# Attention scores per token across heads: operand layout, product split and key eviction

**Trace summary.** The page is one execution under the profiler, slowest core; times in us unless marked ns, Lnnn a source line. Parts: engine busy times, 40 slices in busy tenths (PEclk is TensorE's granted clock), DMA queues, the critical chain, the costliest instruction groups (busy, mean ns, idle before and its releaser), DMA issues.

```text
span 1469.6 us, 43511 instructions; the slowest of 8 cores (1460.7 to 1469.6 us)
## 1 busy us (share of the span) xinstructions
PE 1378.1 (94%) x15363; PEld 965.6 (66%) x15363; DVE 834.4 (57%) x1374; ACT 707.3 (48%) x1258; POOL 858.0 (58%) x558
## 2 busy tenths in 40 slices
PE   3489999999999999999999999999987789999998
PEld 2367777777777777777777777777764445555444
DVE  4256666666665666766666666666678423333333
ACT  2245566656565566566566555555533222222221
POOL 8345666656656656666556555565541256666665
PEclk9689999999999999999999999999998799999999
DMA  9946787777787877877777745444346799999997
GB/s 165 162 116 130 166 190 172 172 174 173 165 181 165 188 168 167 191 170 172 178 168 168 171 136 150 125 139 117 102 132 183 265 241 187 184 183 184 185 170 131
DMA packets 295388, 245.72 MB, mean 167 GB/s; under 512 B 223086, under 2 KB 228206, under 8 KB 295184
## 3 DMA queue, kind: packets, MB, share of 16 engines
q1 hardware_dynamic: 195824, 170.04, 40.3%
q0 software_dynamic: 96992, 72.90, 34.6%
q10 hardware_dynamic: 2368, 0.01, 0.1%
HBM read 133.01 MB, written 121.14 MB: 173 GB/s over the span
## 4 chain that ended last, share of the span: by engine, by line
PE 70%; DVE 12%; issue 7%; DMA 5%; ACT 3%; POOL 1%; DVEq 0%; ACTq 0%; SPq 0%; POOLq 0%
PE DB L527 13%; PE SB L600 10%; PE DB L583 8%; PE DB L766 8%; PE SB L766 5%; PE AVB L630 4%; PE DB L538 4%; PE DB L562 4%; PE TB L509 3%; DVE VST L985 3%; PE AVB L766 2%; DMA WupV<-Wup 2%; ACT xnT L803 2%; PE DB L572 2%; DVE NM L964 2%
## 5 line engine op out<-in xcount | busy, mean ns | idle before, releaser
L283 POOL TENSOR_TENSOR P<-P,R 128x512 bf16<-128x512 bf16 x128 | 134.3, 1049 | 450.4 <-DVE R L975 450.4
L527 PE MATMUL DB<-xnT,WqS 128*128 128x256 bf16 x2048 | 247.0, 275 | 9.4 <-DMA WqS<-Wq 6.8
L583 PE MATMUL DB<-WoutS,OST 128*128 128x512 bf16 x1024 | 248.9, 387 | 1.3 <-ACT OST L853 0.8
L527 PEld LDWEIGHTS DB<-xnT,WqS 128*128 128x128 bf16 x2048 | 196.5, 99 | 36.1 <-issue 12.8
L600 PE MATMUL SB<-Kx,Qx 68*64 68x64 bf16 x2048 | 204.7, 370 | 0.0
L600 PEld LDWEIGHTS SB<-Kx,Qx 68*64 68x64 bf16 x2048 | 179.3, 267 | 24.5 <-issue 16.1
L949 DVE TENSOR_TENSOR Qx<-DB,bqc 128x512 bf16<-128x512 f32 x128 | 88.5, 691 | 167.2 <-PE DB L527 166.7
L583 PEld LDWEIGHTS DB<-WoutS,OST 128*128 128x128 bf16 x1024 | 99.0, 100 | 112.2 <-issue 10.8
L289 POOL TENSOR_TENSOR X<-X,XN 128x1024 f32<-128x1024 f32 x64 | 166.7, 2604 | 0.0
L366 POOL DMA_INDIRECT out<-Rr,idx x71 | 113.1, 1593 | 91.1 <-DVE Rr L1152 49.9
L277 POOL TENSOR_TENSOR LO<-XN,HI 128x1024 bf16<-128x1024 f32 x64 | 146.2, 2285 | 22.4 <-ACT HI L797 22.1
(11 more groups left out here) (144 smaller groups left out, 2174.1 us busy)
## 6 DMA issues: line engine op xcount, KB each, us to landing
X<-x SPq DMA_DIRECT2D x32, 1024.0 KB, 7.3
out<-X SPq DMA_DIRECT2D x64, 512.0 KB, 4.9
xh<-HI SPq DMA_DIRECT2D x64, 256.0 KB, 3.6
vrow<-VST SPq DMA_DIRECT2D x64, 256.0 KB, 3.3
V<-vrow SPq DMA_DIRECT2D x128, 128.0 KB, 3.7
WXS<-ew POOLq DMA_DIRECT2D x64, 256.0 KB, 5.3
WeT<-WXS SPq DMA_DIRECT2D x64, 256.0 KB, 4.4
WeS<-WeT SPq DMA_DIRECT2D x64, 256.0 KB
```

The lines of the kernel that those rows point to most:

```text
L283: g.tensor_tensor(p3, p3, r3, ALU.mult).then_inc(s_scl, 1)
L527: last = t.matmul(db[:, (c % 2)*TT:(c % 2)*TT+TT], WqS[:, kc*D+c*128:kc*D+(c+1)*128], xnT[i % 2][:, kc*TT:(kc+1)*TT], start=(kc == 0), sto ...
L583: last = t.matmul(db[:, :], OST[i % 2][:, c*TT+h*128:c*TT+(h+1)*128], WoutS[:, c*D+half*512:c*D+half*512+512], start=(c == 0), stop=(c == 7))
```

**Timings so far.**

- time, median of 3 runs: 1483.33 us (1474.88 to 1488.67)
- profiled execution, its own time: 1471.24 us
- its span, slowest core: 1469.6 us (cores 1460.7 to 1469.6)
- PE busy, of the span: 1378.1 us (94%)
- DVE busy: 834.4 us (57%)
- ACT busy: 707.3 us (48%)
- POOL busy: 858.0 us (58%)
- one tile, from a V eviction in the chain of waits to the same one a tile later: 33.8 us
- chain that ended last: PE 70%, DVE 12%, issue 7%, DMA 5%, ACT 3%
- of it the scores (PE SB L600): 10%

**Computes.**

```python
B, T, H, Dh = 16, 4096, 16, 64                   # D = 1024; a core has 8192 tokens
xn = layernorm(x)
q = rope(xn @ Wq + bq)                           # (B, T, H, Dh)
k, v = split((xn @ Wdown + bdown) @ Wup + bup)   # per head 2*Dh
k = rope(k)
att = einsum('bthd,btgd->bthg', q, k) / sqrt(64) # heads against heads, inside ONE token
out = einsum('bthg,btgd->bthd', softmax(att), v) @ Wout + bout
e = argmax(xn @ gate_w.T)                        # one of 8 experts
x = x + out + xn + xn @ expert_w[e].T
```

**Change tried.** The score operands are laid out by (parity, group, head pair, token) in place of (parity, head pair, token, group), masks included. A product of 64 query rows becomes two of 32, one for each parity, each written to its own quarter of the output partitions. The keys are evicted by VectorE in place of ScalarE, in runs of 4 elements, with the plain bias; the factor 1/8 moves into the exponential. The rows of P change their order inside a group, so V is loaded with its rows in (head, token) order, 16 loads a tile in place of 4. (Left out: the scaled key bias and its semaphore, and the counts of the waits on the V loads.)

```diff
@@ -213,11 +212,11 @@
         return m if k >= 3 and m < 64 else None
 
 
-    def q_cols(b, grp):
-        return Qx[b][0:68, :].rearrange("p (x g) -> p g x", g=64)[:, grp]
+    def q_cols(b, par, grp):
+        return Qx[b][0:68, par*2048+grp*32:par*2048+grp*32+32]
 
     def k_cols(b, grp):
-        return Kx[b][0:68, :].rearrange("p (o c t g) -> p g t o c", o=2, c=8, t=4)[:, grp]
+        return Kx[b][0:68, :].rearrange("p (o g x) -> p g o x", o=2, g=64)[:, grp]
 
 
 
@@ -307,9 +306,9 @@
                             wup[kc, :, 1, par]).then_inc(s_wuv, 16)
         g.wait_ge(s_c, 2)
         g.affine_select(out=mkQ, in_=mkQ, compare_op=ALU.not_equal, fill=0.0,
-                        base=0, pattern=[[0, 8], [-1, 4], [0, 64]], channel_multiplier=1)
+                        base=0, pattern=[[0, 512], [-1, 4]], channel_multiplier=1)
         g.affine_select(out=mkK, in_=mkK, compare_op=ALU.not_equal, fill=1.0,
-                        base=0, pattern=[[0, 8], [-1, 4], [0, 64]], channel_multiplier=1).then_inc(s_mk, 1)
+                        base=0, pattern=[[0, 512], [-1, 4]], channel_multiplier=1).then_inc(s_mk, 1)
         g.dma_start(WoutS[:, :].rearrange("p (k f) -> p k f", k=8),
                     Wout_d.rearrange("(k p) f -> p k f", p=128)).then_inc(s_wo, 16)
         for h in range(2):
@@ -469,9 +468,10 @@
                     if i >= 2:
                         sy.wait_ge(s_av, 4*(i-1))
                     for o in range(2):
-                        sy.dma_start(V8[b][o][o*64:o*64+64, h*1024:(h+1)*1024].rearrange("p (g d) -> p g d", d=64),
-                                     v_d[b, h*128:(h+1)*128, :].rearrange(
-                                         "(g o t) (q d) -> o (t q) g d", o=2, t=4, d=64)[o]).then_inc(s_v8[h], 16)
+                        for t4 in range(4):
+                            sy.dma_start(V8[b][o][o*64+t4:o*64+64:4, h*1024:(h+1)*1024].rearrange("p (g d) -> p g d", d=64),
+                                         v_d[b, h*128:(h+1)*128, :].rearrange(
+                                             "(g o t) (q d) -> o t q g d", o=2, t=4, d=64)[o, t4]).then_inc(s_v8[h], 16)
             if k == NT - 1:
                 sy.wait_ge(s_dense, U["V3", k] + 1)
                 load_we(2)
@@ -597,8 +597,11 @@
                 for o in range(2):
                     for a2 in range(2):
                         grp = q*16 + blk*4 + a2*2 + o
-                        last = t.matmul(SB[n % 2][a2*64:a2*64+64, blk*128+o*64:blk*128+o*64+64],
-                                        q_cols(i % 2, grp), k_cols(i % 2, grp), start=True, stop=True)
+                        for par in range(2):
+                            rows = a2*64 + par*32
+                            last = t.matmul(SB[n % 2][rows:rows+32, blk*128+o*64:blk*128+o*64+64],
+                                            q_cols(i % 2, par, grp), k_cols(i % 2, grp), start=True, stop=True,
+                                            tile_position=(0, rows))
             last.then_inc(s_smm, 1)
 
         def p_transposes(n):
@@ -856,7 +845,7 @@
             a.wait_ge(s_sub, n + 1)
             if n >= 3:
                 a.wait_ge(s_pt, n - 2)
-            a.activation(Pb[n % 3][:, :], SB[n % 2][:, :], AF.Exp).then_inc(s_exp, 1)
+            a.activation(Pb[n % 3][:, :], SB[n % 2][:, :], AF.Exp, scale=0.125).then_inc(s_exp, 1)
 
         def pt_evac(n):
             a.wait_ge(s_pt, n + 1)
@@ -882,22 +871,14 @@
                     we_evac(we_piece(k, s - 1))
                 if p and s == 0:
                     lat_evac(k)
-                if p and s == 3:
-                    k_evac(k, 3)
                 if s % 2 == 0 and 0 <= n < NQ:
                     exp(n)
-                if p and s == 2:
-                    k_evac(k, 1)
                 if s % 2 == 0 and 0 <= n - 1 < NQ:
                     pt_evac(n - 1)
                 if s % 2 == 1 and 0 <= n - 1 < NQ:
                     av_evac(n - 1)
                 if p and s == 0:
                     gate_evac(k)
-                if p and s == 1:
-                    k_evac(k, 0)
-                if p and s == 2:
-                    k_evac(k, 2)
                 if k + 1 < NT and s in (1, 3):
                     rstd(k + 1, s//2)
                 if k + 1 < NT and s in (2, 4):
@@ -943,9 +924,21 @@
             v.wait_ge(s_dense, u + 1)
             if i >= 2 and j == 0:
                 v.wait_ge(s_smm, 4*(i-1))
-            dst = Qx[i % 2][:, 0:2048].rearrange("p (c t g) -> p c t g", c=8, t=4)[:, 2*j:2*j+2]
-            src = DB[u % 3][:, :].rearrange("p (c g t) -> p c t g", c=2, t=4)
-            bias = bqc[:, 2*j:2*j+2].unsqueeze(2).unsqueeze(3).broadcast_to([128, 2, 4, 64])
+            dst = Qx[i % 2][:, 0:2048].rearrange("p (g c t) -> p c g t", c=8, t=4)[:, 2*j:2*j+2]
+            src = DB[u % 3][:, :].rearrange("p (c g t) -> p c g t", c=2, t=4)
+            bias = bqc[:, 2*j:2*j+2].unsqueeze(2).unsqueeze(3).broadcast_to([128, 2, 64, 4])
+            v.tensor_tensor(dst, src, bias, ALU.add).then_inc(s_df[u % 3], 1)
+
+        def k_evac(i, j):
+            u = U["K" + str(j), i]
+            v.wait_ge(s_dense, u + 1)
+            if i >= 2 and j == 0:
+                v.wait_ge(s_smm, 4*(i-1))
+            if i < 2 and j == 0:
+                v.wait_ge(s_mkst, 96)
+            dst = Kx[i % 2][:, 0:2048].rearrange("p (g c t) -> p c g t", c=8, t=4)[:, 2*j:2*j+2]
+            src = DB[u % 3][:, :].rearrange("p (c g t) -> p c g t", c=2, t=4)
+            bias = bkr[:, 2*j:2*j+2].unsqueeze(2).unsqueeze(3).broadcast_to([128, 2, 64, 4])
             v.tensor_tensor(dst, src, bias, ALU.add).then_inc(s_df[u % 3], 1)
 
         def w_evac(i, j):
@@ -1098,13 +1091,14 @@
         v.wait_ge(s_gt, 1)
         v.tensor_tensor(GWl, GW, GWh, ALU.subtract).then_inc(s_gt, 1)
         v.wait_ge(s_bias, 64)
-        v.tensor_scalar(bk8[:, :], bkr[:, :], 0.125, None, ALU.mult).then_inc(s_bk8, 1)
         for k in range(NT + 2):
             p, w = k < NT, 0 <= k - 2 < NT
             for s in range(8):
                 n = 4*(k-1) + s//2
                 if s % 2 == 0 and 0 <= n < NQ:
                     row_max(n)
+                if p and s == 2:
+                    k_evac(k, 1)
                 if p and s < 4:
                     q_evac(k, s)
                 if k == NT - 1 and s == 3:
@@ -1118,6 +1112,8 @@
                     w_evac(k - 2, s - 5)
                 if s % 2 == 0 and 0 <= n < NQ:
                     p_sum(n)
+                if p and s in (1, 2, 3):
+                    k_evac(k, (0, 2, 3)[s - 1])
                 if p and s in (3, 5):
                     v_evac(k, s - 3)
                 if k + 1 < NT and s in (1, 3):
```

More of the change, by code:

```diff
@@ L151, in build_core @@
     bkr = s1("bkr", [128, 8], F32)
-    bk8 = s1("bk8", [128, 8], F32)
     bdc = s1("bdc", [128, 2], F32)
@@ L186, in build_core @@
     s_wo = sem("wout_loaded"); s_bias = sem("bias_loaded"); s_gf = sem("gate_loaded"); s_brow = sem("bout_rows_loaded"); s_bv = sem("v_bias_rows_loaded")
-    s_bk8 = sem("bk8_done"); s_gt = sem("gate_split"); s_gtt = sem("gate_transposed"); s_gte = sem("gate_T_evacuated"); s_x = [sem(f"x_loaded{r}") for r in range(XR)]
+    s_gt = sem("gate_split"); s_gtt = sem("gate_transposed"); s_gte = sem("gate_T_evacuated"); s_x = [sem(f"x_loaded{r}") for r in range(XR)]
     s_bn = sem("bn_done"); s_mv = sem("mean_var_done"); s_lv = sem("ln_var_done"); s_rs = sem("rstd_done"); s_xn = sem("xn_done"); s_xa = sem("x_plus_xn"); s_xs = sem("xsum_done")
@@ L460, in sp @@
                     if i >= 2:
-                        sy.wait_ge(s_v8[h], 32*(i-1))
+                        sy.wait_ge(s_v8[h], 128*(i-1))
                     sy.dma_start(v_d[b, h*128:(h+1)*128, :], VST[h][:, :]).then_inc(s_vst[h], 16)
@@ L617, in av @@
             if q % 2 == 0:
-                t.wait_ge(s_v8[q//2], 32*(i+1))
+                t.wait_ge(s_v8[q//2], 128*(i+1))
             if n == 0:
@@ L823, in gate_evac @@
             a.copy(SC[:, 32*i:32*i+32], DB[u % 3][:, 0:32]).then_inc(s_df[u % 3], 1)
[L825 to L837, removed]
         def numbers(b):
```

**After the run.** Slower: a run takes 3.4% more time than it did.

The changed kernel took 1527.86 us (median of 5 runs) against 1475.53 us of the kernel before on the same chip: a ratio of 1.0337 (95% interval 1.0275 to 1.0398), slower. Most of the loss lies in the first stage: between the two profiled executions (spans 1469.6 and 1525.2 us) the last query matmul moves from 1101.1 to 1148.8 us, 47.7 of 55.6 us. The other 8 us come behind it.

What follows compares the result with a forecast made beforehand. The prediction took TensorE to bound the kernel: 87 us saved on the score products, 29 us given back to TensorE's waits, net minus 58 us, 1425 us; 8 in 10 between 1385 and 1462 us.

Steps and rivals of the forecast that it cites:

- The step that failed: SyncE's queue: 12 more V loads a tile, about 0.84 us of issue each, some 10 us, fit into its slack.
- The size of the gain: TensorE's score units: 0.95 us each in place of 1.63, 0.68 us less, 87 us over 128 units.
- The bound from the AV unit: Score products on TensorE: AV moves 32 columns in 21 ns, so a pair takes 21 to 42 ns, likeliest 30.
- The given-back term: TensorE waiting on banks and normalised rows, as key evictions crowd VectorE's first half: 0.9 us a tile, 29 us.
- The strongest other way: Score pairs floor near 50 ns, VectorE adds 1 us a tile: about 1515 us; slower by over 1% had 0.06.

**Why the prediction was wrong.**

**The step that failed.** The prediction priced the 12 added V loads at some 10 us of SyncE's queue a tile and said that they "fit into its slack". They do not, and this is the main cause: the changed kernel takes 1527.9 us, with V loaded by the 4 loads a tile of before and nothing else altered 1427.1 us. (Whether their number or their form, each on every fourth partition, counts more was not tried.) The price was near (the loads took 8.2 us more; the prediction read it from one pair of loads); the slack was not counted, and it could have been. From 300 to 1000 us of the kernel before, SyncE waited 218 us for other engines, 10.4 us a tile. Its waits for its own transfers to land, 253 us, aren't slack for these loads, which don't stand between a transfer and the wait for it. 10.4 less 8.2 leaves 2.2 us in a tile of 33.5 us; but the forecast itself shortened the tile to 31 us and so took 2.5 us of the same slack.

**What no term of the sum held.** Once the queue has no slack, its issues bunch. The 1 MB load of x and 768 KB of stores of expert pieces came right ahead of the move of the queries' odd half, which landed after 7.8 us in place of 3.6. The keys' move, and the key mask that a tile's first score unit waits for, were issued only behind it. Moving the load of x behind the key mask, all 16 V loads kept, gave 1440.6 us. That saves two things at once, the late landing and SyncE's wait for the earlier store of the rows, and no run parts them; in the last tiles, without the stores, the changed kernel's round was 32.1 us where it had been 36.5 (313.3 to 897.6 us, 16 rounds). The Trainium skill says on its page "DMA: Bandwidth & Descriptors", section "Queues, rings and completion order", that SyncE's transfers share one ring on each of the 16 DMA engines and are consumed in ring order; the later landings agree with that.

**What TensorE paid.** Per tile of 35.8 us, it waited 3.1 us for the key mask (60.2 us in 19.5 tiles). Behind a long wait it ran its latent unit in up to 3.6 us in place of 1.92, in one tile at a granted clock of 0.55; that is 1.3 us a tile on average (63.3 us for 20 units, against 1.92 each). Together that is 4.4 us, nearly what the four faster score units gave (4 x 1.2). Other waits (transposes of the next tile, AV, banks) rose from 0.3 to 2.2 us a tile. These terms make the tile longer by 1.5 of the measured 2.3 us; the rest isn't assigned.

**The size of the gain.** That the products' reads or form make them cheap was right in direction and undersized: one unit went from 1.56 to 0.35 us in the chain of waits (1.63 to 0.42 with its drain), 1.2 us and not 0.68, so 155 us over 128 units and not 87. The bound from the AV unit, 21 to 42 ns a pair, was too high even at its lower end: a pair takes 11 ns, or 13 counted with the drain as the prediction counted AV's 21. A 512-column V matmul takes 0.225 us (two in 0.45 us in the chain of the kernel before), so the 32 x 64 moving columns one after another would take 0.9 us, an estimate; in 0.35 us the products of the four column positions must overlap. The Trainium skill's page "TensorEngine Tiling (Array Packing)", section "Key Properties", says that different tiles can load weights and multiply in parallel, and the trace agrees. How much of the gain is the contiguous reads and how much the split wasn't tried apart. The Trainium skill's page "SBUF — State Buffer", section "Specifications (TRN2)", gives SBUF lines of 16 bytes, each new line at a penalty. With the old stride of 128 bytes every element was on a new line; no run shows that effect alone.

**The given-back term.** The prediction gave back 0.9 us a tile, 29 us, for TensorE waiting on banks and on the normalised rows, because of the keys' evictions on VectorE. With the queue cleared (4 V loads, x loaded later), moving the keys back to ScalarE took the time from 1415.0 to 1395.2 us: the evictions' part is 20 us, near the term. In the changed kernel as it stands that move changed nothing (1532.5 us), since SyncE's queue hid it.

But the waits themselves are larger than the term. With the queue cleared TensorE waits 2.4 us a tile, and 1.9 us with the keys on ScalarE too, where it waited 0.3 before; half of it is for ScalarE's copies of the transposed rows (22.3 of 44.3 us in 700). So even the fastest of these kernels gained 83 us (1478.4 to 1395.2) of the 155 that the cheaper products took off TensorE: its tile is 2.8 us shorter and not 4.8. No run takes these other waits away.

**The range.** 1427.1 us without the added loads, beside a forecast of 1425, is partly luck: a gain nearly twice as large, against other waits that no term held and waits on the mask that were still in 9 tiles. The strongest other way named in the prediction, products with a floor near 50 ns, was the wrong rival; the price of a queue whose issues and landings alone set the round wasn't among them.

**What to carry to other kernels.**

Count the slack of an in-order DMA queue as a resource of its own: its waits for engines only, per round, less what the change takes off the round. The sum is an upper bound: the old kernel, with some 5.4 us of loads added to a slack of 10.4, already waited for the key mask in 9 tiles. When a transfer that the next stage waits for stands behind bulk in the same queue, it lands late (7.8 us in place of 3.6 here); put the small, urgent moves first. And when TensorE is made faster, ask what the old, slower one had been hiding: 12 loads more cost 1.5% beside the old products and 7% beside the new ones, though the old kernel's loads were also the cheaper ones to issue (0.45 against 0.59 us).

**What the runs showed of the hardware.**

- 32 products of 32 weight columns and 64 moving columns on 68 rows, spread over four column positions, took 0.35 us, 11 ns each, where 16 strided ones of 64 by 64 took 1.56 us, 98 ns each.
- From 300 to 900 us of the changed kernel, idles of 1.4 to 5.2 us in 17 tiles were followed by a slow latent unit (up to 3.6 us where it takes 1.92 at full clock; 0.55 was the clock of one such stretch, 646 to 651 us). With the wait removed the mean clock from 300 to 1000 us was 1.00. In all, 60.2 us of idle brought 24.9 us of slower latent units behind it: the wait cost about four tenths more than it lasted.
- A V load of 32 KB took 0.59 us of issue (median) on every fourth partition and 0.45 us on 16 neighbouring ones, one of 128 KB on 64 partitions 0.65 us: a quarter of the bytes did not bring the issue near a quarter. The landing was 2.6 us (32 KB, every fourth partition) against 3.8 (128 KB). The Trainium skill's page "DMA: Bandwidth & Descriptors", section "Rules for kernel authors", advises to merge transfers under 64 KB as mostly overhead; the trace agrees, and what it cost here was the queue's time.
